# A state-space mixer's SiLU through a hyperbolic tangent of the halved value, on eight cores

## The chip, the cores and the metric

The kernel runs on one Trainium2 chip, on 8 of its cores. Every core runs the same program on its own share of the data, and the cores do not wait for each other in the stage that this text is about. The time is the device time in microseconds (us) of the slowest core. The engines of a core are TensorE (PE, with its weight loads as PEld), VectorE (DVE), ScalarE (ACT), GpSimd (POOL) and SyncE (SP, which issues the DMAs). Each works through its own queue in order, and they meet at semaphores.

## What is computed

Two layers: a Mamba-2 style mixer with a quantized feed-forward network, then a linear attention with memories and a mixture of experts. The change touches the mixer alone:

```
xBC = xBCzA[..., :CONV_DIM]                 # 1536 channels: x 512, B 512, C 512
z   = xBCzA[..., CONV_DIM:CONV_DIM+D_INNER] # 512 channels
xBC = silu(conv1d(xBC, 4 taps) + conv1d_bias)
dt  = softplus(A_log);  x_in = x / dt
y   = chunked scan of (x_in * dt, -dt, B, C) in chunks of 128 tokens
yf  = y + D * x_in
out = (yf * silu(z + z_bias)) @ out_proj_w.T
```

silu(v) is v / (1 + exp(-v)), which is the same as h * (1 + tanh(h)) with h = v / 2.

## The kernel before

A core handles 2048 tokens of the mixer. The channels lie on the 128 partitions. The projection is made in 64 tiles of 128 channels by 512 tokens: four groups of tokens, with 16 tiles in each. Tiles 0 to 11 of a group (CONV = 12) go through the convolution into the ring `xbc`, tiles 12 to 15 are the gate z and go into `gate`. The scan runs over 16 chunks of 128 tokens, and each chunk is cut into four units. A unit is the decay matrix of 16 of the 64 heads. So there are 64 units, and every engine runs the same Python loop `body` over n from -16 to 71. q is the chunk within a group of four and s (0 to 3) the unit in its chunk, so that "s = 3" below is the last unit of a chunk.

What each engine does in the body of unit n:

- **PE** makes the decay exponents of unit n+2 (L507, `decays`), multiplies the decayed matrices of unit n with x (L368), makes projection tile n+18 (L74 to L76, `make_tiles`) and in some units the token sums (L555, L561), the scores (L517), the state products (L528, L538), the transposes (L345, L439, L446, L471) and, at s = 3, the output product. The two banks of `ps_proj` alternate, so tile n+18 waits until tile n+16 has been read.
- **ACT** copies the turned result out of PSUM (`turned_y`, L641), at s = 0 copies `x_blocks` (L653) and takes the exponential of the sums (L624), takes the exponential of unit n+2 (L619), copies the scores (`cb`, L667), and starts tile n+18 (L688 for a convolved tile, L698 for a gate tile). At s = 3, in units 3, 7, ..., 47, it then takes the SiLU of four tiles in one batch (L735), those numbered n+13 to n+16.
- **DVE** adds the other three taps of the convolution of tile n+17 (three instructions of L896), assembles y (L996), at s = 0 scales x and y (L919, L931, L938), at s = 2 and s = 3 updates the state (L983, which multiplies the state in place by a row of `sums`, and L987), and at s = 3 adds the residual (L976, after the first tap), takes the reciprocal of the time steps of the chunk after next (L962), and scales the output from the state (`tmp`, L967).
- **POOL** multiplies the decay matrices of unit n+1 by the scores (L808, two instructions), at s = 2 makes `yg_lo` (L820), at s = 0 adds `tmp` to y (L825), and at s = 3 multiplies the reciprocals by the D row (L828).

Gate tiles need no taps. DVE has therefore no L896 in the units n = 11 to 14, 27 to 30 and 43 to 46, and none from 47 on. Tiles end with unit 45, and the last batch of SiLU is in unit 47.

## Time and profile before

| | |
|---|---|
| median of 3 runs | 731.45 us (730.88 to 748.21) |
| time of the profiled execution | 731.65 us |
| its span on the slowest core, core 4 | 729.9 us |
| spans of all cores | 716.5 to 729.9 us |
| busy, share of the span | PE 86%, DVE 67%, ACT 52%, POOL 46% |
| mixer's 64 units on core 4 | from about 68 to 387 us |

The rows of the trace are of core 4. A row of the timeline gives the start in us, the duration in us, the engine, the line, the operation, the tile written and the tiles read, how many instructions it merges, and in brackets how long the engine had been idle and whose work ended that. The granted clock (PEclk) is a share of full speed: 1.00 is 2.4 GHz and 0.50 is 1.2 GHz.

### The profile page before, as it was taken

Reading aid. Unit: us, or ns where it says so; the run is one execution under the profiler, and the core shown is the slowest. Engines: PE = TensorE matmul, PEld = TensorE weight load, DVE = VectorE, ACT = ScalarE, POOL = GpSimd, SP = SyncE. Lnnn points to the kernel's source line nnn. Section 1 sums busy time; section 2 is a strip of 40 time slices with the busy share of each in tenths; the row PEclk is TensorE's granted clock in tenths of the full one; section 3 lists DMA queues with packets and bytes.
Section 4 is the critical chain, followed back from the end, with each engine's and each line's share of the span. In section 5 each row is a group of like instructions: output and inputs, shape, how many; then the busy total and the mean of one; then the engine's idle time right before and its main releaser. Section 6 shows DMA issues by size and latency. Waiting matters only on the chain. (4 is left out here: it accounts for less than half of the span.)

```text
span 729.9 us, 15166 instructions; the slowest of 8 cores (716.5 to 729.9 us)
## 1 busy us (share of the span) xinstructions
PE 629.4 (86%) x5752; PEld 505.2 (69%) x5752; DVE 487.9 (67%) x1042; ACT 379.6 (52%) x659; POOL 333.7 (46%) x301
## 2 busy tenths in 40 slices
PE   5889999999999999989894599987997978689994
PEld 4767676666677766767663478876896766668883
DVE  2885878489754888443633688865998668655556
ACT  3693777878776778764431254423784501251320
POOL 3764857657554775665763300001643416222231
PEclk9996999999999999976867799997998989999998
DMA  8200100000000000040000500005241000000000
GB/s 250 94 20 5 36 13 13 14 10 10 13 14 14 13 15 14 6 143 13 15 18 1 192 0 1 1 1 165 87 131 32 2 2 0 3 2 0 1 1 29
DMA packets 32184, 25.47 MB, mean 35 GB/s; under 512 B 16248, under 2 KB 27828, under 8 KB 32112
## 3 DMA queue, kind: packets, MB, share of 16 engines
q1 hardware_dynamic: 30496, 22.90, 10.7%
q10 hardware_dynamic: 1616, 1.61, 0.7%
q8 instruction: 46, 0.75, 0.4%
q14 instruction: 26, 0.21, 0.1%
HBM read 23.18 MB, written 1.31 MB: 34 GB/s over the span
## 5 line engine op out<-in xcount | busy, mean ns | idle before, releaser
L808 POOL TENSOR_TENSOR mix_decay<-mix_decay,mix_cb 128x512 f32<-128x512 f32 x128 | 160.7, 1280 | 36.4 <-ACT mix_cb L667 21.6
L896 DVE SCALAR_TENSOR_TENSOR mix_xbc<-mix_ps_proj,keep_small,mix_xbc 128x512 f32<-128x512 f32 x144 | 107.7, 750 | 12.2 <-ACT mix_xbc L688 8.7
L619 ACT ACTIVATE mix_decay<-mix_ps_decay 128x1024 f32<-128x1024 f32 x64 | 65.8, 1028 | 45.7 <-PE mix_ps_decay L507 45.6
L74 PE MATMUL mix_ps_proj<-keep_x_hi,keep_w_hi 128*128 128x512 f32 x120 | 56.5, 471 | 7.7 <-DVE mix_xbc L896 4.3
L983 DVE TENSOR_TENSOR mix_state<-mix_state,mix_sums 128x256 f32<-128x256 f32 x32 | 28.5, 891 | 48.7 <-PE mix_ps_off L528 48.7
L368 PE MATMUL mix_ps_misc<-mix_decay,mix_x_blocks 128*32 128x128 f32 x1024 | 43.7, 291 | 14.3 <-POOL mix_decay L808 9.3
L688 ACT ACTIVATE mix_xbc<-mix_ps_proj,keep_small 128x512 f32<-128x512 f32 x48 | 37.4, 778 | 33.0 <-PE mix_ps_proj L76 33.0
L76 PE MATMUL mix_ps_proj<-keep_x_hi,keep_w_lo 128*128 128x512 f32 x120 | 49.4, 412 | 0.0
L2168 POOL TENSOR_TENSOR moe_h_lo<-moe_h,moe_h_hi 128x512 fp32r<-128x512 f32 (+1 forms) x20 | 22.3, 1124 | 59.2 <-ACT moe_h_hi L2144 59.2
L996 DVE TENSOR_TENSOR mix_y<-mix_y,mix_ps_diag 64x128 f32<-64x128 f32 x128 | 36.4, 284 | 19.3 <-PE mix_ps_diag L471 16.3
L75 PE MATMUL mix_ps_proj<-keep_x_lo,keep_w_hi 128*128 128x512 f32 x120 | 49.2, 410 | 0.0
L528 PE MATMUL mix_ps_off<-mix_state,mix_xbc 64*64 64x64 f32 x512 | 47.6, 240 | 0.0
L368 PEld LDWEIGHTS mix_ps_misc<-mix_decay,mix_x_blocks 128*32 128x32 f32 x1024 | 25.7, 113 | 31.2 <-issue 18.2
L528 PEld LDWEIGHTS mix_ps_off<-mix_state,mix_xbc 64*64 64x64 f32 x512 | 39.3, 150 | 7.7 <-issue 7.5
L507 PE MATMUL mix_ps_decay<-keep_mov,keep_stat 94*128 94x512 bf16 x128 | 41.6, 409 | 2.7 <-ACT mix_decay L619 2.7
L1421 POOL COPY sum_v_ones<-sum_before_own 128x16 f32<-128x16 f32 x12 | 5.1, 435 | 81.0 <-DMA sum_before_own<-before_own 78.8
L828 POOL TENSOR_TENSOR mix_d_over_dt<-mix_d_over_dt,keep_d_row 128x64 f32<-128x64 f32 x16 | 5.2, 323 | 72.9 <-DVE mix_d_over_dt L962 72.9
L74 PEld LDWEIGHTS mix_ps_proj<-keep_x_hi,keep_w_hi 128*128 128x128 f32 x120 | 23.7, 197 | 19.3 <-DVE mix_xbc L896 6.8
L641 ACT ACTIVATE mix_turned_y<-mix_ps_misc 128x256 f32<-128x256 f32 x64 | 24.4, 381 | 22.5 <-PE mix_ps_misc L368 21.5
L2134 ACT ACTIVATE moe_sil<-moe_ps_g 128x512 f32<-128x512 f32 x17 | 10.2, 599 | 49.5 <-PE moe_ps_g L76 49.5
L1413 POOL TENSOR_TENSOR experts_gu_lo<-sum_gu_raw,experts_gu_hi 128x512 fp32r<-128x512 f32 x17 | 24.2, 1424 | 24.8 <-ACT experts_d_hi L1383 24.8
L1155 ACT ACTIVATE ffn_sig<-ffn_ps_gate 128x512 f32<-128x512 f32 x24 | 14.4, 598 | 39.4 <-PE ffn_ps_up L1107 39.4
(447 smaller groups left out, 1884.7 us busy)
## 6 DMA issues: line engine op xcount, KB each, us to landing
sum_gu_raw<-w_gate_up SPq DMA_DIRECT2D x8, 512.0 KB, 3.7
keep_mov<-parts_scratch SPq DMA_DIRECT2D x192, 4.0 KB
all_u<-x_groups SPq DMA_DIRECT2D x4, 512.0 KB, 10.5
mix_xbc<-w_proj SPq DMA_DIRECT2D x4, 512.0 KB, 11.2
mix_x_res<-x SPq DMA_DIRECT2D x16, 128.0 KB, 2.1
sum_d_raw<-w_down SPq DMA_DIRECT2D x8, 256.0 KB, 4.0
keep_stat<-parts_scratch SPq DMA_DIRECT2D x96, 8.0 KB
mix_xbc<-w1T SPq DMA_DIRECT2D x1, 768.0 KB, 5.4
```

The costliest lines, as they stand in the source:

```text
L74: nc.tensor.matmul(out, l_hi, r_hi, start=first, stop=False)
L75: nc.tensor.matmul(out, l_hi, r_lo, start=False, stop=False)
L76: return nc.tensor.matmul(out, l_lo, r_hi, start=False, stop=last)
L368: mm = nc.tensor.matmul(stage[32 * k:32 * k + 32, t * P:(t + 1) * P], x_blocks[:, q % 2, h:h + 2].rearrange("z h b p -> z (h b p)"), decay ...
L507: mm = nc.tensor.matmul(ps_decay[:, t, :], stat[:, k, g, :], mov[:, k, g * 512:(g + 1) * 512], start=True, stop=True)
L528: mm = nc.tensor.matmul(out[:, cols], xbc[rows, 8 + k, toks], state[rows, k], start=True, stop=True)
L619: nc.scalar.activation(decay[:, unit % 2], ps_decay[:], ACT.Exp).then_inc(exp_done, 1)
L688: nc.scalar.activation(xbc[:, j, at:at + GROUP], projected, ACT.Identity, bias=conv_b[:, j:j + 1], scale=conv_w[:, j, 0:1]).then_inc(begun, 1)
L808: mm = nc.gpsimd.tensor_tensor(d4[:, t], d4[:, t], cb[:, sc % 2, g:g + 1, :].broadcast_to([P, 8, Q]), ALU.mult)
L896: mm = nc.vector.scalar_tensor_tensor(to, ps_proj[:, tile % 2], conv_w[:, j, 3 - d:4 - d], to, ALU.mult, ALU.add)
L983: nc.vector.tensor_tensor(st, st, el.broadcast_to([P, 4, 8, HP]), ALU.mult).then_inc(state_ready, 1)
L996: nc.vector.tensor_tensor(to, to, pairs[Q * a:Q * a + Q, :, a, blk, :], ALU.add).then_inc(assembled, 1)
```

## The change

Four parts, all in `mixer_phase`.

1. The convolution weights, its bias and the gate's bias are halved once (`halves`, one DVE instruction at the start), and the gate's projection is scaled by 0.5, so that `xbc` and `gate` hold h = v/2. The 12 tiles of the first group still take SiLU on ACT, now with a scale of 2 (and the first group's gate is unchanged).
2. For the other 48 tiles the batch of SiLU is gone. Unit n of 0 to 47 ends on ACT with one Tanh of tile n+16 into one of two slots of `tanhs`.
3. Unit n of 1 to 48 gets one new DVE instruction, L961 of the changed kernel: `(tanhs + 1) * h`, tile n+15, in place. Both of its tensors lie in SBUF. ACT's Tanh waits until the slot is free, by a count on `final`.
4. On POOL the product of the reciprocals with the D row moves from s = 3 to the next chunk's s = 0, behind the product of unit n+1 and ahead of the addition of `tmp`.

```diff
+        tanhs = b.sb("tanhs", [P, 2, GROUP])
+        halves = b.sb("halves", [P, 5 * CONV + 4])
...
-            tile = n + AHEAD - 5
-            return (tile, tile + 4) if tile % 4 == 0 and tile < UNITS else (0, 0)
...
                         nc.scalar.activation(gate[:, g % 2, z], projected, ACT.Identity,
-                                             bias=z_b[:, z:z + 1]).then_inc(gate_read, 1)
+                                             bias=half_z_b[:, z:z + 1], scale=0.5).then_inc(gate_read, 1)
...
                 for tile in range(*silus_of(n)):
+                    act.wait_ge(conv_read, tile + 1)
+                    nc.scalar.activation(half_of(tile), half_of(tile), ACT.Silu, scale=2.0).then_inc(final, 1)
+                if 0 <= n < UNITS - 16:
+                    tile = n + 16
                     g, j = tile // 16, tile % 16
                     if j < CONV:
                         act.wait_ge(conv_read, CONV * g + j + 1)
-                        at = g % 2 * GROUP
-                        half = xbc[:, j, at:at + GROUP]
                     else:
                         act.wait_ge(gate_read, 4 * g + j - CONV + 1)
-                        half = gate[:, g % 2, j - CONV]
-                    nc.scalar.activation(half, half, ACT.Silu).then_inc(final, 1)
+                    if n >= 2:
+                        act.wait_ge(final, finished(g, j - 1))
+                    nc.scalar.activation(tanhs[:, tile % 2], half_of(tile), ACT.Tanh).then_inc(tanh_ready, 1)
...
+            def d_row_times(c):
+                pool.wait_ge(inverse_ready, c + 1)
+                nc.gpsimd.tensor_tensor(d_over_dt[:, c % 2], d_over_dt[:, c % 2], keep["d_row"][:], ALU.mult).then_inc(d_ready, 1)
...
+                if inside(i, 4, q + 1, CHUNKS) and s == 0 and c >= 0:
+                    d_row_times(c + 1)
                 if inside(i, 4, q, CHUNKS) and s == 0:
                     sl = q % 2
...
-                if inside(i, 4, q + 2, CHUNKS) and s == 3:
-                    pool.wait_ge(inverse_ready, c + 3)
-                    nc.gpsimd.tensor_tensor(d_over_dt[:, q % 2], d_over_dt[:, q % 2], keep["d_row"][:], ALU.mult).then_inc(d_ready, 1)
...
+            v.wait_ge(small_in, 16)
+            nc.vector.tensor_scalar(halves[:], small[:], 0.5, None, ALU.mult).then_inc(halves_ready, 1)
...
+                if 1 <= n < UNITS - 15:
+
+                    tile = n + 15
+                    v.wait_ge(tanh_ready, n)
+                    nc.vector.scalar_tensor_tensor(half_of(tile), tanhs[:, tile % 2], 1.0, half_of(tile), ALU.add, ALU.mult).then_inc(final, 1)
```

ACT's queue around the end of a chunk, before: the end of unit 7 (s = 3) and the start of unit 8.

```order
L619 ACTIVATE mix_decay<-mix_ps_decay 128x1024
L688 ACTIVATE mix_xbc<-mix_ps_proj,keep_small 128x512
L735 ACT_TABLE_LOAD
L735 ACTIVATE mix_xbc<-mix_xbc 128x512 x4
L641 ACTIVATE mix_turned_y<-mix_ps_misc 128x256
L653 ACTIVATE mix_x_blocks<-mix_ps_turn 64x64x8 x2
L624 ACT_TABLE_LOAD
L624 ACTIVATE mix_sums<-mix_ps_misc 128x192
```

The same place after the change:

```order
L624 ACTIVATE mix_decay<-mix_ps_decay 128x1024
L694 ACTIVATE mix_xbc<-mix_ps_proj,mix_halves 128x512
L744 ACTIVATE mix_tanhs<-mix_xbc 128x512
L647 ACTIVATE mix_turned_y<-mix_ps_misc 128x256
L659 ACTIVATE mix_x_blocks<-mix_ps_turn 64x64x8 x2
L629 ACTIVATE mix_sums<-mix_ps_misc 128x192
L624 ACTIVATE mix_decay<-mix_ps_decay 128x1024
L694 ACTIVATE mix_xbc<-mix_ps_proj,mix_halves 128x512
L744 ACTIVATE mix_tanhs<-mix_xbc 128x512
L647 ACTIVATE mix_turned_y<-mix_ps_misc 128x256
```

Two table loads and four SiLUs have become one Tanh, and each later unit has its own Tanh, between the start of its tile and the next unit's `turned_y`. Over the whole program ACT has 33 table loads before and 9 after.

DVE's queue over the second half of a chunk (units 6 and 7), before:

```order
L996 TENSOR_TENSOR mix_y<-mix_y,mix_ps_diag 64x16x8 x4
L983 TENSOR_TENSOR mix_state<-mix_state,mix_sums 128x256
L987 TENSOR_TENSOR mix_state<-mix_state,mix_ps_turn 128x256
L896 SCALAR_TENSOR_TENSOR mix_xbc<-mix_ps_proj,keep_small,mix_xbc 128x512 x3
L983 TENSOR_TENSOR mix_state<-mix_state,mix_sums 128x256
L987 TENSOR_TENSOR mix_state<-mix_state,mix_ps_turn 128x256
L896 SCALAR_TENSOR_TENSOR mix_xbc<-mix_ps_proj,keep_small,mix_xbc 128x512
L976 TENSOR_TENSOR all_u<-mix_ps_misc,mix_x_res 128x256
L896 SCALAR_TENSOR_TENSOR mix_xbc<-mix_ps_proj,keep_small,mix_xbc 128x512 x2
L962 RECIPROCAL mix_d_over_dt<-keep_dt 128x64
```

The same after the change (L1005 and L1009 are the state update, L913 the taps, L998 the residual):

```order
L1018 TENSOR_TENSOR mix_y<-mix_y,mix_ps_diag 64x16x8 x4
L1005 TENSOR_TENSOR mix_state<-mix_state,mix_sums 128x256
L1009 TENSOR_TENSOR mix_state<-mix_state,mix_ps_turn 128x256
L913 SCALAR_TENSOR_TENSOR mix_xbc<-mix_ps_proj,mix_halves,mix_xbc 128x512 x3
L961 SCALAR_TENSOR_TENSOR mix_xbc<-mix_tanhs,mix_xbc 128x512
L1005 TENSOR_TENSOR mix_state<-mix_state,mix_sums 128x256
L1009 TENSOR_TENSOR mix_state<-mix_state,mix_ps_turn 128x256
L913 SCALAR_TENSOR_TENSOR mix_xbc<-mix_ps_proj,mix_halves,mix_xbc 128x512
L998 TENSOR_TENSOR all_u<-mix_ps_misc,mix_x_res 128x256
L913 SCALAR_TENSOR_TENSOR mix_xbc<-mix_ps_proj,mix_halves,mix_xbc 128x512 x2
L961 SCALAR_TENSOR_TENSOR mix_xbc<-mix_tanhs,mix_xbc 128x512
L984 RECIPROCAL mix_d_over_dt<-keep_dt 128x64
```

Each unit has one more instruction, behind its taps and at s = 3 ahead of the reciprocal.

POOL's queue from the end of one chunk to the middle of the next, before:

```order
L820 TENSOR_TENSOR mix_yg_lo<-mix_yg,mix_yg_hi 128x512
L808 TENSOR_TENSOR mix_decay<-mix_decay,mix_cb 128x512 x2
L828 TENSOR_TENSOR mix_d_over_dt<-mix_d_over_dt,keep_d_row 128x64
L808 TENSOR_TENSOR mix_decay<-mix_decay,mix_cb 128x512 x2
L825 TENSOR_TENSOR mix_y<-mix_y,mix_tmp 128x512
L808 TENSOR_TENSOR mix_decay<-mix_decay,mix_cb 128x512 x4
```

and after:

```order
L833 TENSOR_TENSOR mix_yg_lo<-mix_yg,mix_yg_hi 128x512
L821 TENSOR_TENSOR mix_decay<-mix_decay,mix_cb 128x512 x4
L787 TENSOR_TENSOR mix_d_over_dt<-mix_d_over_dt,keep_d_row 128x64
L840 TENSOR_TENSOR mix_y<-mix_y,mix_tmp 128x512
L821 TENSOR_TENSOR mix_decay<-mix_decay,mix_cb 128x512 x4
```

The product of the chunk's second unit no longer stands behind the wait for DVE's reciprocal.

## Rows read from the trace of the kernel before

**Rows 1.** The profile page, its first line: the profiled execution's span.
```profile
span 729.9 us, 15166 instructions; the slowest of 8 cores (716.5 to 729.9 us)
```

**Rows 2.** Stages: length, then busy us of PE, PEld, DVE, ACT, POOL; PEclk, DMA.
```profile
246.00:267.00 21.00, 19.30 (x248) 14.81 (x243) 17.09 (x34) 15.98 (x26) 12.91 (x12) 1.00 0.06 13
120.00:141.00 21.00, 19.57 (x248) 14.92 (x248) 10.86 (x26) 15.82 (x27) 13.01 (x12) 1.00 0.06 13
323.00:343.00 20.00, 19.50 (x193) 14.41 (x186) 7.12 (x21) 7.24 (x13) 10.66 (x10) 0.56 0.06 14
```

**Rows 3.** Groups by line: count, busy us, mean ns of one, idle before.
```profile
L735 ACT ACTIVATE mix_xbc<-mix_xbc 128x512 f32<-128x512 f32 x48 | 26.4, 620 | 0.1
L735 ACT ACT_TABLE_LOAD x13 | 16.7, 1283 | 0.2
L624 ACT ACT_TABLE_LOAD x12 | 15.4, 1283 | 0.2
...
L896 DVE SCALAR_TENSOR_TENSOR mix_xbc<-mix_ps_proj,keep_small,mix_xbc 128x512 f32<-128x512 f32 x144 | 107.7, 750 | 12.2 <-ACT mix_xbc L688 8.7
```

**Rows 4.** Timeline of ACT at the start of a chunk.
```profile
170.32 1.28 ACT L735 ACT_TABLE_LOAD   x1
...
175.19 1.28 ACT L624 ACT_TABLE_LOAD   x1
...
178.27 0.39 ACT L641 ACTIVATE mix_turned_y<-mix_ps_misc 128x256 f32<-128x256 f32 x1
```

**Rows 5.** Timeline of PE over the same stretch.
```profile
174.94 0.42 PE L561 MATMUL mix_ps_misc<-keep_dt,keep_sum_masks 128*64 128x32 f32 x8
...
176.91 0.65 PE L368 MATMUL mix_ps_misc<-mix_decay,mix_x_blocks 128*32 128x128 f32 x16 [0.75 <-POOL mix_decay L808]
...
178.72 0.68 PE L517 MATMUL mix_ps_misc<-mix_xbc 64*64 64x64 f32 x16 [0.33 <-ACT mix_turned_y L641]
```

**Rows 6.** Timeline of DVE in the second half of that chunk.
```profile
183.62 1.19 DVE L983 TENSOR_TENSOR mix_state<-mix_state,mix_sums 128x256 f32<-128x256 f32 x1 [0.70 <-PE mix_ps_off L528]
...
185.26 2.32 DVE L896 SCALAR_TENSOR_TENSOR mix_xbc<-mix_ps_proj,keep_small,mix_xbc 128x512 f32<-128x512 f32 x3
...
188.52 0.42 DVE L983 TENSOR_TENSOR mix_state<-mix_state,mix_sums 128x256 f32<-128x256 f32 x1 [0.79 <-PE mix_ps_off L528]
...
191.86 0.42 DVE L976 TENSOR_TENSOR all_u<-mix_ps_misc,mix_x_res 128x256 f32<-128x256 f32 x1 [1.72 <-PE mix_ps_misc L76]
```

**Rows 7.** Timeline of PE: the start of the chunk's last projection tile.
```profile
188.67 0.59 PE L74 MATMUL mix_ps_proj<-keep_x_hi,keep_w_hi 128*128 128x512 f32 x1
```

**Rows 8.** Timeline of POOL over the same chunk.
```profile
177.80 5.00 POOL L808 TENSOR_TENSOR mix_decay<-mix_decay,mix_cb 128x512 f32<-128x512 f32 x4 [0.32 <-ACT mix_decay L619]
183.27 1.27 POOL L820 TENSOR_TENSOR mix_yg_lo<-mix_yg,mix_yg_hi 128x512 fp32r<-128x512 f32 x1 [0.47 <-ACT mix_yg_hi L645]
185.60 2.52 POOL L808 TENSOR_TENSOR mix_decay<-mix_decay,mix_cb 128x512 f32<-128x512 f32 x2 [1.07 <-ACT mix_cb L667]
194.27 0.33 POOL L828 TENSOR_TENSOR mix_d_over_dt<-mix_d_over_dt,keep_d_row 128x64 f32<-128x64 f32 x1 [6.14 <-DVE mix_d_over_dt L962]
```

**Rows 9.** Timeline of DVE in a later stage: an instruction with both tensors in SBUF.
```profile
518.52 0.68 DVE L1448 SCALAR_TENSOR_TENSOR sum_phi<-sum_e,sum_r 128x512 f32<-128x512 f32 x1
...
522.15 1.76 DVE L1448 SCALAR_TENSOR_TENSOR sum_phi<-sum_e,sum_r 128x512 f32<-128x512 f32 x1
```

**Rows 10.** Timeline of POOL beside the second of these.
```profile
521.93 1.43 POOL L1413 TENSOR_TENSOR experts_gu_lo<-sum_gu_raw,experts_gu_hi 128x512 fp32r<-128x512 f32 x1 [0.43 <-ACT experts_d_hi L1383]
```

**Rows 11.** Timeline of PE at the last batch of SiLU.
```profile
319.72 0.66 PE L555 MATMUL mix_ps_misc<-keep_dt,keep_sum_masks 128*128 128x64 f32 x4 [1.86 <-ACT mix_turned_y L641]
```

**Rows 12.** Timeline of POOL: L828 in the last chunks, one per chunk.
```profile
317.20 0.32 POOL L828 TENSOR_TENSOR mix_d_over_dt<-mix_d_over_dt,keep_d_row 128x64 f32<-128x64 f32 x1 [2.37 <-DVE mix_d_over_dt L962]
...
341.04 0.32 POOL L828 TENSOR_TENSOR mix_d_over_dt<-mix_d_over_dt,keep_d_row 128x64 f32<-128x64 f32 x1 [5.48 <-DVE mix_d_over_dt L962]
...
358.17 0.32 POOL L828 TENSOR_TENSOR mix_d_over_dt<-mix_d_over_dt,keep_d_row 128x64 f32<-128x64 f32 x1 [4.09 <-DVE mix_d_over_dt L962]
```

More of the change, by code:

```diff
@@ L161, in mixer_phase @@
          du_ready, bt_done, btok_ready, cb_done, cb_ready, off_done, st_done, state_ready, reset_ready, off_read,
-         y_ready, yt_done, gated, yg_hi_ready, yg_lo_ready, out_done, bn_done, stat_done, stage_done, stage_read, out_read, off_half, inverse_ready, d_ready, mags_ready, mags_done, limits_ready) = (b.sem(n) for n in (
+         y_ready, yt_done, gated, yg_hi_ready, yg_lo_ready, out_done, bn_done, stat_done, stage_done, stage_read, out_read, off_half, inverse_ready, halves_ready, tanh_ready, d_ready, mags_ready, mags_done, limits_ready) = (b.sem(n) for n in (
             "init x_hi_ready x_lo_ready proj_done begun conv_read gate_read wrapped taps final bias_set "
@@ L182, in mixer_phase @@
         small = keep["small"]
-        conv_w = small[:, 0:4 * CONV].rearrange("p (t k) -> p t k", k=4)
-        conv_b, z_b = small[:, 4 * CONV:5 * CONV], small[:, 5 * CONV:5 * CONV + 4]
+        conv_w = halves[:, 0:4 * CONV].rearrange("p (t k) -> p t k", k=4)
+        conv_b, half_z_b = halves[:, 4 * CONV:5 * CONV], halves[:, 5 * CONV:5 * CONV + 4]
+        z_b = small[:, 5 * CONV:5 * CONV + 4]
         ident, sum_masks, mov, stat = (keep[n] for n in ("ident", "sum_masks", "mov", "stat"))
@@ L240, in silus_of, with half_of @@
         def silus_of(n):
-            if n < 0:
-                return {-8: (0, 2), -7: (2, 4), -6: (4, 7), -5: (7, 9), -4: (9, 12)}.get(n, (0, 0))
-            tile = n + AHEAD - 5
-            return (tile, tile + 4) if tile % 4 == 0 and tile < UNITS else (0, 0)
+            return {-8: (0, 2), -7: (2, 4), -6: (4, 7), -5: (7, 9), -4: (9, 12)}.get(n, (0, 0))
+        def half_of(tile):
+            g, j = tile // 16, tile % 16
+            return xbc[:, j, g % 2 * GROUP:(g % 2 + 1) * GROUP] if j < CONV else gate[:, g % 2, j - CONV]
         def finished(g, count):
@@ L631, in _ @@
             act.wait_ge(small_in, 16)
+            act.wait_ge(halves_ready, 1)
             act.wait_ge(init, 6)
```

6 lines of the change are left out of this document (4 added, 2 removed).

## The prediction

> **What bounds the kernel now.** I read the table of stages first. In a chunk whose units all have a convolved tile, PE is busy for 19.30 of 21 us, at full granted clock, against 17.09 for DVE, 15.98 for ACT and 12.91 for POOL [rows 2]. Such a chunk takes 20.9 us, and PE sets it. DVE is close behind: it has about 3.9 us of idle time in the chunk. In a chunk with gate tiles DVE is busy for only 10.86 us [rows 2], and there it has 10 us to spare. So the mixer has two kinds of chunk. Of the twelve in which PE makes tiles, chunks 0 to 2 of each group of four (nine in all) have taps in their first three units, and chunk 3 (three in all) has almost none. The remaining four chunks at the end have no tiles and no SiLU.
>
> The timelines of one chunk show where PE's 1.6 us of idle time are. Most stand behind the batch of SiLU: the second unit's L368 waits 0.75 us for POOL's product, and L517 waits 0.33 us for ACT's `turned_y` [rows 5]. ACT's two table loads lie just ahead of that [rows 4]. POOL had waited 6.14 us for DVE's reciprocal (L828), and the late product stood behind that wait [rows 8]. Elsewhere in the mixer POOL's idle time holds up nobody. DVE's idle time in the second half of the chunk is made of three waits for PE: 0.70, 0.79 and 1.72 us [rows 6]. These three, with what is left of the 3.9, are all that can absorb new work on DVE.
>
> **Removed on ACT.** 12 loads at L735 (13 less the one of the first batch, which stays) and 12 at L624, each 1.283 us [rows 3]: 24 x 1.283 = 30.8 us of ACT. ACT itself is no bound, so only what PE waits for counts. The Tanh has no row. Its nearest is the SiLU of the same tile, 620 ns [rows 3], and I take that; even at 1.0 us ACT would have 16 - 2.6 + 1.5 = 15 us in a chunk of 21. The load ahead of the sums (1.28) goes, and one Tanh (0.62) now stands between it and the `turned_y` for which L517 waits: a gain of 0.66. The sums cannot begin before PE's L561 ends, at 175.36, where the load ended at 176.47 [rows 4, 5], so 0.17 of it is lost. That leaves **0.5 us per chunk**. It cannot be less than 0 or more than PE's whole idle time, 1.6 us.
>
> The Trainium skill (ScalarE: Activation LUTs, What ACT_TABLE_LOAD costs) adds a drain of about 1.38 us to each switch. By its figure 24 switches would give ACT an estimated 64 us; the trace shows the next activation directly behind a load, so I go by 1.283.
>
> **Moved on POOL.** The product of the second unit no longer waits for the reciprocal. It can start as soon as its exponential is there, which takes away the 0.75 us of L368. But the same PE stretch then waits for `turned_y`, so this is worth nothing beyond the 0.5 above. The D row product (0.33 us, [rows 8]) now comes behind it; DVE needs it only at the scaling of y, behind the assembly and three taps of the next unit, and the addition of `tmp` comes earlier than before, not later. If that cover were gone, DVE would wait for one of POOL's products, 1.3 us per instruction.
>
> **Added on DVE.** One instruction per unit, 48 in all, 512 columns, both tensors in SBUF. Its price has a row: 0.68 us where POOL is idle [rows 9]. Issued back to back I count 0.64 us. Four per chunk are 2.6 us, or 17.1 + 2.6 = 19.7 of 20.9. By busy time alone it fits.
>
> It also has a second price. The same instruction took 1.76 us where a POOL instruction had begun 0.22 us earlier and ran for 1.43 us [rows 9, 10]: it ended 0.55 us behind POOL's end, so it had not begun before POOL was done. L983, which also reads two SBUF tensors, takes 0.42 us with POOL idle and 1.19 us at 183.62, where POOL's L820 runs from 183.27 to 184.54 [rows 6, 8]. L896 reads one tensor from PSUM and stays at 750 ns [rows 3]. So each new instruction that meets a running POOL instruction waits up to 1.27 us. The Trainium skill (SBUF — State Buffer, Who interferes with whom) says this as a rule: a DVE instruction with two SBUF inputs and a GpSimd instruction that reads SBUF exclude each other for a whole instruction. By that rule, the trace agrees.
>
> Where do the four fall? The one at s = 3 comes while POOL waits for the reciprocal: no lock. The one at s = 0 falls among POOL's four products (177.80 to 182.80), and the one at s = 1 near L820 [rows 8]. The one at s = 2 falls between products. Two in each chunk are therefore exposed, each for 0 to 1.27 us; I take the middle, 0.64.
>
> **What this does to a full chunk.** Follow DVE to the end of the taps of the third unit, for which PE waits with the last tile:
>
> - three new instructions have passed (s = 3 of the chunk before, s = 0, s = 1): +1.9
> - two locks: +1.3 (0 to 2.5)
> - the wait of 0.70 ahead of L983 is swallowed [rows 6]: -0.7
> - the lock of L983 itself, 0.77 now, moves: I take +0.3 (-0.77 to +0.5)
>
> DVE ends those taps 2.8 us later. Now they end at 185.26 + 2.23 = 187.5, and PE begins its tile at 188.67 [rows 6, 7], a slack of 1.2. PE is late by 2.8 - 1.2 = **+1.6 us**, and from there everything up to the residual moves along, since the residual waits for PE (1.72, [rows 6]) and the next tile waits for the taps behind it. The 0.5 us of ACT does not help, since PE only reaches the wait sooner. Bounds: without locks 1.9 - 0.7 - 0.77 = 0.4, under the slack, so the chunk gains 0.5; with every lock at its full length 1.9 + 2.5 - 0.7 + 0.5 - 1.2 = +3.0.
>
> **The sum**, against the profiled execution's own 731.65 us (span 729.9, [rows 1]), which is the median of 731.45 but for 0.2:
>
> - nine full chunks x 1.6: +14.4 (-4.5 to +27)
> - three gate chunks x 0.5: -1.5 (-4.8 to 0)
> - the last batch, in unit 47: PE waited 1.86 us for `turned_y` behind it [rows 11]. It keeps the usual 0.3: -1.5
> - the clock behind that wait. The granted clock was 0.56 over the 20 us that follow, that is, mostly 1.2 GHz [rows 2], and that chunk took 341.04 - 317.20 = 23.84 us where the next took 17.13 [rows 12]. With the idle time gone the clock may stay at 2.4 GHz. That is worth 0 to 6.7 us on core 4; I take half: -3.4
> - the one DVE instruction for the halves, before the first tile, beside loads and DMAs: 0
>
> 14.4 - 1.5 - 1.5 - 3.4 = +8.0. **Forecast: 740 us**, 1.1% slower, within the 2% that a measurement of this kernel can tell from no change.
>
> **The rivals.**
>
> *The new instructions fit (0.18).* POOL has shifted too, and the locks fall into gaps. Each chunk then gains 0.5: 12 x 0.5 + 1.5 + 3.4 = 11 us, or about 721; with some locks up to 735. For it: 8 us of POOL's chunk are idle. Against it: at s = 0 four products run back to back.
>
> *Faster by over 2% (0.12).* The same, and PE's idle time of 1.6 us per chunk goes entirely: 12 x 1.6 + 1.5 + 6.7 = 27 us, or 704. It decides from 14.6 us of gain on. Against it: `turned_y` still stands behind a Tanh.
>
> *Slower by over 2%: the new stalls lower the clock (0.25).* A full chunk would have one gap of about 2 us on PE, as long as the 1.86 us behind which the clock fell [rows 11]. A chunk at half clock costs 6.7 us [rows 12]. One such chunk over my sum passes the bound (746.1), two give 753; locks at their full length alone give 731.65 + 27 - 6.4 = 752.
>
> *The tables are loaded anyway (under 0.01).* If exp and tanh did not share a table, 48 units would add 96 loads, 123 us. In the compiled order of the change no load stands in the loop, so I leave it out of the chances.
>
> **How the numbers follow.** Forecast case, 735 to 746: 0.45. Fits: 0.18. Faster by over 2% (under 716.8): 0.12. Slower by over 2% (over 746.1): 0.25. Within 2%: 0.45 + 0.18 = 0.63. The range from 722 to 756 leaves out nearly all of the fast case and the end of the slow one; the forecast case's own range is 735 to 746.
>
> **What would show it.** In the profile after: 9 table loads on ACT and Tanh near 0.62; POOL's wait ahead of the D row product short and the product of the second unit earlier; L961 near 0.68 at least and over 1.0 us in the mean, with maxima near 1.9; DVE busy over 20 us in a full chunk; a full chunk at 22 to 23 us and a gate chunk under 20.9; PE waiting for DVE at the third and fourth unit instead of for POOL and ACT at the second; and the stretch after the last Tanh at a clock above 0.56. I am wrong if the full chunk stays at or under 20.9 us, which would mean that the locks or the slack were misjudged.

## The result: 1.3% slower, and the profile of the changed kernel

The changed kernel takes 1.013 times the time of the kernel before (95% interval 1.0081 to 1.018). In some executions of any of these kernels the cores of one die run at a lower clock and take some per cent longer; the ratios leave these out. The profiled execution took 743.39 us, of which 741.6 are the span, against 731.65 and 729.9 before [rows 1]. Rows are of a run's slowest core, which is core 5 here, except where the text names another.

The head of the page, the changed kernel:

```profile
span 741.6 us, 15238 instructions; the slowest of 8 cores (727.2 to 741.6 us)
## 1 busy us (share of the span) xinstructions
PE 632.5 (85%) x5752; PEld 506.4 (68%) x5752; DVE 534.5 (72%) x1091; ACT 348.1 (47%) x635; POOL 342.3 (46%) x301
```

The groups by line, for the same lines as in [rows 3] and for the new ones (columns: busy us, mean ns of one, idle before and who ended it):

```profile
L744 ACT ACTIVATE mix_tanhs<-mix_xbc 128x512 f32<-128x512 f32 x36 | 22.6, 628 | 0.0
L624 ACT ACT_TABLE_LOAD x1 | 1.3, 1283 | 0.0
...
L961 DVE SCALAR_TENSOR_TENSOR mix_xbc<-mix_tanhs,mix_xbc 128x512 f32<-128x512 f32 x36 | 40.4, 1123 | 0.0
L961 DVE SCALAR_TENSOR_TENSOR mix_gate<-mix_tanhs,mix_gate 128x512 f32<-128x512 f32 x12 | 13.2, 1098 | 0.0
L1005 DVE TENSOR_TENSOR mix_state<-mix_state,mix_sums 128x256 f32<-128x256 f32 x32 | 26.7, 835 | 29.0 <-PE mix_ps_off L533 28.7
```

The loads are gone (L624 keeps one of twelve, nine are left in the program) and the tanh costs what the SiLU did. The product on DVE is the surprise in size: 48 instructions take 53.6 us, 1.12 us each, where alone they would take 0.68 (the shortest of them here).

The stages that answer to [rows 2], a full chunk, the last 8 us of that chunk, and the first chunk without tiles (length, busy us of PE, PEld, DVE, ACT, POOL; granted clock as a share of 2.4 GHz, DMA):

```profile
204.00:227.00 23.00, 20.48 (x224) 15.38 (x228) 19.71 (x37) 12.88 (x23) 13.36 (x11) 0.93 0.05 11
219.00:227.00 8.00, 7.47 (x64) 6.03 (x68) 5.16 (x12) 2.27 (x4) 2.54 (x2) 0.79 0.03 4
341.00:356.00 15.00, 13.16 (x204) 9.90 (x204) 9.34 (x24) 8.03 (x15) 13.26 (x12) 1.00 0.09 18
```

Now what PE waits for. First the kernel before (lines 528, 368, 471, 517 and 446 are there what 533, 373, 476, 522 and 451 are in the changed one), then the changed kernel:

```profile
L528 PE MATMUL mix_ps_off<-mix_state,mix_xbc 64*64 64x64 f32 x512 | 47.6, 240 | 0.0
L368 PE MATMUL mix_ps_misc<-mix_decay,mix_x_blocks 128*32 128x128 f32 x1024 | 43.7, 291 | 14.3 <-POOL mix_decay L808 9.3 <-issue 4.8
L471 PE MATMUL mix_ps_diag<-keep_ident,mix_turned_y 128*128 128x128 f32 x128 | 26.5, 291 | 0.6 <-ACT mix_turned_y L641 0.6
L517 PE MATMUL mix_ps_misc<-mix_xbc 64*64 64x64 f32 x512 | 24.1, 239 | 5.1 <-ACT mix_turned_y L641 3.7 <-DVE mix_xbc L855 1.4
...
L446 PE MATMUL mix_ps_off<-keep_ident,mix_y 128*128 128x128 f32 x64 | 11.4, 305 | 5.1 <-DVE mix_y L996 5.1
```

```profile
L533 PE MATMUL mix_ps_off<-mix_state,mix_xbc 64*64 64x64 f32 x512 | 46.0, 235 | 6.3 <-DVE mix_state L1009 6.3
L373 PE MATMUL mix_ps_misc<-mix_decay,mix_x_blocks 128*32 128x128 f32 x1024 | 41.7, 281 | 5.5 <-POOL mix_decay L821 3.5 <-issue 1.8
L476 PE MATMUL mix_ps_diag<-keep_ident,mix_turned_y 128*128 128x128 f32 x128 | 26.4, 290 | 5.7 <-DVE mix_y L1018 5.1 <-ACT mix_turned_y L647 0.6
L522 PE MATMUL mix_ps_misc<-mix_xbc 64*64 64x64 f32 x512 | 22.7, 229 | 9.1 <-ACT mix_turned_y L647 7.7 <-DVE mix_xbc L872 1.4
...
L451 PE MATMUL mix_ps_off<-keep_ident,mix_y 128*128 128x128 f32 x64 | 10.5, 286 | 9.5 <-DVE mix_y L1018 9.5
```

The idle time ahead of L368 (L373), mostly a wait for POOL, went from 14.3 to 5.5 us, while that for `turned_y` grew from 3.7 to 7.7. In its place PE also waits for DVE at two lines where it never did: L476, which overwrites `ps_diag` once the assembly (L1018) has read it, and L533, which needs the state that L1009 has updated. Together 11.4 us. A third wait for the assembly, at L451 at the start of a chunk, was there before and went from 5.1 to 9.5 us.

One such place, in a full chunk. DVE, POOL and PE, starts and lengths in us:

```profile
210.82 1.34 DVE L961 SCALAR_TENSOR_TENSOR mix_xbc<-mix_tanhs,mix_xbc 128x512 f32<-128x512 f32 x1
212.08 2.31 DVE L913 SCALAR_TENSOR_TENSOR mix_xbc<-mix_ps_proj,mix_halves,mix_xbc 128x512 f32<-128x512 f32 x3
214.31 1.74 DVE L961 SCALAR_TENSOR_TENSOR mix_xbc<-mix_tanhs,mix_xbc 128x512 f32<-128x512 f32 x1
...
216.30 1.22 DVE L1018 TENSOR_TENSOR mix_y<-mix_y,mix_ps_diag 64x128 f32<-64x128 f32 x4
217.55 1.40 DVE L1005 TENSOR_TENSOR mix_state<-mix_state,mix_sums 128x256 f32<-128x256 f32 x1
219.05 0.42 DVE L1009 TENSOR_TENSOR mix_state<-mix_state,mix_ps_turn 128x256 f32<-128x256 f32 x1
```

```profile
214.23 1.26 POOL L833 TENSOR_TENSOR mix_yg_lo<-mix_yg,mix_yg_hi 128x512 fp32r<-128x512 f32 x1 [0.94 <-ACT mix_yg_hi L651]
216.15 2.52 POOL L821 TENSOR_TENSOR mix_decay<-mix_decay,mix_cb 128x512 f32<-128x512 f32 x2 [0.66 <-ACT mix_cb L673]
```

```profile
217.58 0.44 PE L476 MATMUL mix_ps_diag<-keep_ident,mix_turned_y 128*128 128x128 f32 x2 [0.70 <-DVE mix_y L1018]
...
219.53 0.50 PE L533 MATMUL mix_ps_off<-mix_state,mix_xbc 64*64 64x64 f32 x5 [0.94 <-DVE mix_state L1009]
...
221.76 0.91 PE L74 MATMUL mix_ps_proj<-keep_x_hi,keep_w_hi 128*128 128x512 f32 x1
```

Read it from the left. The second unit's L961 begins to count at 214.31; POOL's L833 had begun at 214.23 and ends at 215.49; L961 ends at 216.05, 0.56 us behind that end. So it stood still for some 1.1 us of its 1.74. Behind it the assembly is late, and PE waits 0.70 us. Now L1005 falls into POOL's next product (216.15 to 218.67) and takes 1.40 us instead of 0.42, and PE waits another 0.94 us. (The first instruction of the extract, the first unit's L961, took 1.34 us beside POOL's decay products; those of the third and fourth unit ran at 0.68.) A projection matmul, 0.50 us elsewhere in the chunk, then takes 0.91: the granted clock of the last 8 us of the chunk is 0.79.

**Where the time is.** On every core DVE takes its reciprocal (L962 before, L984 after) once in a chunk, at the same place of its queue in all the kernels. From the second of its 16 starts on they cut the mixer in 14 intervals: nine full chunks, three gate chunks (the fourth, eighth and twelfth) and two of the four chunks at the end that have no tiles ("last two"). POOL's D row product follows the reciprocal. It is no good mark across these kernels: at its new place it can stand behind another product of POOL, and where the first full chunk begins it starts 2.3 us later behind the reciprocal than at its old one. Three of its starts at the end of the changed kernel, which answer to [rows 12]:

```profile
340.38 0.31 POOL L787 TENSOR_TENSOR mix_d_over_dt<-mix_d_over_dt,keep_d_row 128x64 f32<-128x64 f32 x1
355.45 0.31 POOL L787 TENSOR_TENSOR mix_d_over_dt<-mix_d_over_dt,keep_d_row 128x64 f32<-128x64 f32 x1
370.93 0.32 POOL L787 TENSOR_TENSOR mix_d_over_dt<-mix_d_over_dt,keep_d_row 128x64 f32<-128x64 f32 x1 [0.39 <-DVE mix_d_over_dt L984]
```

The sums of the intervals, each the mean over the eight cores, with all the kernels of this study (us; the labels are explained below):

```
kernel              nine full   three gate   last two   all 14   span of the slowest core
before                187.2        63.6        38.2      289.0      729.9
after                 206.3        64.6        31.1      302.0      741.6
drow_only             185.8        63.4        38.1      287.3      728.9
tanh_only             195.0        64.8        38.1      297.8      739.2
stt_tiny              181.6        59.6        31.1      272.3      711.8
half_width            184.7        60.4        31.1      276.2      715.9
nolock_before         187.0        63.2        36.1      286.4      728.0
nolock_after          181.5        60.9        30.6      273.0      715.9
regroup               209.1        70.3        32.5      312.0      751.6
deferred              187.6        62.1        30.7      280.3      722.7
second_only           187.1        62.0        31.6      280.7      722.3
deferred_mixed        187.9        61.5        31.5      281.0      719.0
deferred_drow_old     189.1        64.7        32.6      286.4      728.5
```

All 14 grew by 13.0 us: full chunks +19.1 (2.1 each), gate chunks +1.0, the last two -7.1. The interval ahead of them is 1.6 us shorter (19.8 to 18.2), so the mixer lost 11.4 us, close to the 11.7 us of the span.

The 19.1 us of the full chunks have two halves. PE's idle time in them grew from 15.8 to 24.6 us, by 8.8. Its busy time grew from 171.3 to 181.7 us, by 10.4, for nearly the same matmuls, while the mean granted clock of these chunks fell from 0.99 to 0.95 (all means over the cores). So beside 8.8 us of waits stand 10.4 us of longer matmuls. That the waits are what lowers the clock is argued and not shown by itself: in `second_only`, without the two new waits, PE's idle time falls to 13.6 us and its busy time to 173.5. In the last two chunks it is the other way round: 6.2 of the 7.1 us gained are busy time of PE, and the granted clock went from 0.74 and 0.99 to 1.00 in both.

### The profile page after: what moved, and what is told of

It is laid out like the page before. It is cut to its first block and busy times, and to the rows that moved or that the text cites. A ratio compares the mean times of both kernels' runs of the same rounds, so it can differ in the third digit from the quotient of the medians.

```text
span 741.6 us, 15238 instructions; the slowest of 8 cores (727.2 to 741.6 us)
## 1 busy us (share of the span) xinstructions
PE 632.5 (85%) x5752; PEld 506.4 (68%) x5752; DVE 534.5 (72%) x1091; ACT 348.1 (47%) x635; POOL 342.3 (46%) x301
## 3 DMA queue, kind: packets, MB, share of 16 engines
q10 hardware_dynamic: 1616, 1.61, 0.8%
## 5 line engine op out<-in xcount | busy, mean ns | idle before, releaser
L821 POOL TENSOR_TENSOR mix_decay<-mix_decay,mix_cb 128x512 f32<-128x512 f32 x128 | 170.1, 1353 | 71.6 <-ACT mix_decay L624 57.3
L913 DVE SCALAR_TENSOR_TENSOR mix_xbc<-mix_ps_proj,mix_halves,mix_xbc 128x512 f32<-128x512 f32 x144 | 107.6, 749 | 11.8 <-ACT mix_xbc L694 8.2
L624 ACT ACTIVATE mix_decay<-mix_ps_decay 128x1024 f32<-128x1024 f32 x64 | 65.8, 1028 | 45.7 <-PE mix_ps_decay L512 45.0
L74 PE MATMUL mix_ps_proj<-keep_x_hi,keep_w_hi 128*128 128x512 f32 x120 | 60.3, 502 | 8.7 <-DVE mix_xbc L913 5.6
L694 ACT ACTIVATE mix_xbc<-mix_ps_proj,mix_halves 128x512 f32<-128x512 f32 x48 | 37.5, 781 | 36.4 <-PE mix_ps_proj L76 36.4
L75 PE MATMUL mix_ps_proj<-keep_x_lo,keep_w_hi 128*128 128x512 f32 x120 | 52.1, 434 | 0.0
L76 PE MATMUL mix_ps_proj<-keep_x_hi,keep_w_lo 128*128 128x512 f32 x120 | 52.0, 433 | 0.0
L533 PE MATMUL mix_ps_off<-mix_state,mix_xbc 64*64 64x64 f32 x512 | 46.0, 235 | 6.3 <-DVE mix_state L1009 6.3
L1005 DVE TENSOR_TENSOR mix_state<-mix_state,mix_sums 128x256 f32<-128x256 f32 x32 | 26.7, 835 | 29.0 <-PE mix_ps_off L533 28.7
L533 PEld LDWEIGHTS mix_ps_off<-mix_state,mix_xbc 64*64 64x64 f32 x512 | 37.6, 145 | 13.7 <-DVE mix_state L1009 8.4
L373 PE MATMUL mix_ps_misc<-mix_decay,mix_x_blocks 128*32 128x128 f32 x1024 | 41.7, 281 | 5.5 <-POOL mix_decay L821 3.5
L1018 DVE TENSOR_TENSOR mix_y<-mix_y,mix_ps_diag 64x128 f32<-64x128 f32 x128 | 36.2, 283 | 13.4 <-PE mix_ps_diag L476 10.4
L647 ACT ACTIVATE mix_turned_y<-mix_ps_misc 128x256 f32<-128x256 f32 x64 | 24.6, 385 | 41.9 <-PE mix_ps_misc L373 41.8
L961 DVE SCALAR_TENSOR_TENSOR mix_xbc<-mix_tanhs,mix_xbc 128x512 f32<-128x512 f32 x36 | 40.4, 1123 | 0.0
L373 PEld LDWEIGHTS mix_ps_misc<-mix_decay,mix_x_blocks 128*32 128x32 f32 x1024 | 24.5, 109 | 21.6 <-issue 15.6
L522 PEld LDWEIGHTS mix_ps_misc<-mix_xbc 64*64 64x64 f32 x512 | 18.3, 138 | 23.1 <-ACT mix_turned_y L647 14.9
## 6 DMA issues: line engine op xcount, KB each, us to landing
mix_xbc<-w_proj SPq DMA_DIRECT2D x4, 512.0 KB, 11.7
```

Of the source, the lines that this page charges most:

```text
L74: nc.tensor.matmul(out, l_hi, r_hi, start=first, stop=False)
L75: nc.tensor.matmul(out, l_hi, r_lo, start=False, stop=False)
L76: return nc.tensor.matmul(out, l_lo, r_hi, start=False, stop=last)
L373: mm = nc.tensor.matmul(stage[32 * k:32 * k + 32, t * P:(t + 1) * P], x_blocks[:, q % 2, h:h + 2].rearrange("z h b p -> z (h b p)"), decay ...
L533: mm = nc.tensor.matmul(out[:, cols], xbc[rows, 8 + k, toks], state[rows, k], start=True, stop=True)
L624: nc.scalar.activation(decay[:, unit % 2], ps_decay[:], ACT.Exp).then_inc(exp_done, 1)
```

## The experiments

**The two halves of the change.** `drow_only` is the kernel before with nothing but POOL's D row product moved; `tanh_only` is the changed kernel with that product at its old place.

```diff
+                if inside(i, 4, q + 1, CHUNKS) and s == 0 and c >= 0:
+                    d_row_times(c + 1)
...
-                if inside(i, 4, q + 2, CHUNKS) and s == 3:
-                    pool.wait_ge(inverse_ready, c + 3)
-                    nc.gpsimd.tensor_tensor(d_over_dt[:, q % 2], d_over_dt[:, q % 2], keep["d_row"][:], ALU.mult).then_inc(d_ready, 1)
```

> The kernel before with POOL's D row product moved alone; SiLU and its table loads stay. If the added DVE work is what costs (theory A), nothing here costs: the full chunk stays at 20.9 us or falls by up to 0.5 (the wait of L517 for turned_y, behind two table loads, stays), and the tail chunks fall from about 17.1 us to about 15.1, since there POOL's product is the late piece: 3 x 2 = 6 us, about 725 us. Rival B (the moved product, starting earlier, meets more DVE instructions and that is the cost): full chunks over 21.5 us and 735 us or more.

> The changed kernel with POOL's D row product back at the end of the chunk. Theory A: full chunks at 22.6 us or more as after the change, tail chunks at 17 us as before, about 743 + 6 = 749 us. Rival B: full chunks at or under 20.9 us and 725 us or less.

Measured: `drow_only` 727.54 us, ratio to before 0.9945 (0.9916 to 0.9973). `tanh_only` 743.38 us, ratio 1.0172 (1.0137 to 1.0207); its L956 (the same product as L961) has a mean of 1.09 us. The first is 2.5 us over what was expected, the second 5.6 us under it.

The move alone is a small gain, and the tanh is the loss. But the table shows that the two do not add up stage by stage. Put on top of the tanh, the move lengthens the nine full chunks by 11.3 us (195.0 to 206.3) and shortens the last two by 7.0 (38.1 to 31.1); on the kernel before it does neither (-1.4 and -0.1). With the instructions in this order the gain at the end needs both halves. It does not need the move as such: `deferred_drow_old` below has the product at its old place and takes 32.6 us there. The 11.3 us in the full chunks I put down to timing, and the second unit of a full chunk in `tanh_only` (core 5) shows how:

```profile
254.82 0.78 DVE L956 SCALAR_TENSOR_TENSOR mix_xbc<-mix_tanhs,mix_xbc 128x512 f32<-128x512 f32 x1
```

```profile
253.77 1.28 POOL L817 TENSOR_TENSOR mix_decay<-mix_decay,mix_cb 128x512 f32<-128x512 f32 x1
255.00 1.75 POOL L829 TENSOR_TENSOR mix_yg_lo<-mix_yg,mix_yg_hi 128x512 fp32r<-128x512 f32 x1
```

There POOL is still busy with the products that had queued behind the reciprocal, DVE comes 0.18 us ahead of L829, and POOL loses: its product takes 1.75 us, DVE's 0.78. In the changed kernel POOL is 0.08 us ahead and DVE loses. It is so each time and no chance: on that core the two meet in eight chunks of the changed kernel, L833 is ahead by 0.06 to 0.20 us in all of them, and L961 takes 1.61 to 1.76 us.

**What the instruction on DVE costs in all.** `stt_tiny` runs L961 on 4 of its 512 columns and leaves the rest of SiLU's product out; `half_width` runs it on 256.

```diff
-                    nc.vector.scalar_tensor_tensor(half_of(tile), tanhs[:, tile % 2], 1.0, half_of(tile), ALU.add, ALU.mult).then_inc(final, 1)
+                    nc.vector.scalar_tensor_tensor(half_of(tile)[:, 0:256], tanhs[:, tile % 2, 0:256], 1.0, half_of(tile)[:, 0:256], ALU.add, ALU.mult).then_inc(final, 1)
```

> The changed kernel with the new DVE instruction on 4 columns in place of 512 (most of the SiLU's second half is left out, its waits and its place stay). Theory A: its free price falls from 0.68 to about 0.15 us, but a lock is paid whatever the size: mean near 0.5 us, full chunks near 21.0 us, about 728 us. Rival C (it is ACT's Tanh and the semaphores around it that cost): full chunks stay at 22.5 us, 740 us or more.

> The changed kernel with the SiLU product of L961 on 256 of its 512 columns (leaves the other half of the product out). Lock theory: its own work falls by about 0.27 us and its waits for POOL stay, so the mean goes from 1.11 to about 0.8 us and the maxima stay above 1.5 us; the span falls by about half of what the run on 4 columns gave, to 725 to 732 us. Rival (its price is proportional to its work): the mean halves to 0.55 us.

```profile
L961 DVE SCALAR_TENSOR_TENSOR mix_xbc<-mix_tanhs,mix_xbc 128x4 f32<-128x4 f32 x36 | 15.8, 440 | 0.0
```

```profile
L961 DVE SCALAR_TENSOR_TENSOR mix_xbc<-mix_tanhs,mix_xbc 128x256 f32<-128x256 f32 x36 | 26.8, 743 | 0.0
L961 DVE SCALAR_TENSOR_TENSOR mix_gate<-mix_tanhs,mix_gate 128x256 f32<-128x256 f32 x12 | 10.8, 897 | 0.0
```

`stt_tiny` has a span of 711.8 us and a time of 713.63. (It was executed once, as were `half_width` and the two `nolock` kernels below.) The 728 expected missed by 14: the product costs 741.6 - 711.8 = 29.8 us, and everything else in the change gains 729.9 - 711.8 = 18.1 us at least. The shortest instruction on 4 columns takes 0.15 us. The mean of the 36 is 0.44, but one of them alone, near the start, took 4.83 us; all 48 have a mean of 0.38, and 0.29 without that one.

In `half_width` the 36 fell by 0.38 us each and the 48 from 53.6 to 37.6 us, a mean of 0.78 for 1.12. The shortest fell from 0.68 to 0.42, so the wait above it went from 0.44 to 0.37 us: the work was halved and the waits nearly stayed, against the rival of a price in proportion to the work (0.55). On 4 columns 0.23 are left (0.14 without the one of 4.83), so the waits are not free of the size either. The time expected was wrong: 16 us less on DVE gave 25.7 us of span (715.9), most of what 4 columns give. These three widths look like a step and not a slope: in `half_width` L476 and L533 have no wait for DVE.

**Whether POOL is the cause.** The decay product of POOL is replaced by memsets of about its length, which read nothing (this leaves the product of the decay with the scores out), in the kernel before and in the changed one.

```diff
+                    wait(pool, pad_done, n + 1)
+                    nc.gpsimd.memset(pad[:], 0.01).then_inc(pad_done, 1)
...
-                        mm = nc.gpsimd.tensor_tensor(d4[:, t], d4[:, t],
-                                                     cb[:, sc % 2, g:g + 1, :].broadcast_to([P, 8, Q]), ALU.mult)
+                        mm = nc.gpsimd.memset(decay[:, (m + 1) % 2, t], 0.01)
```

> The kernel before, with POOL's two decay products of a unit replaced by memsets (two of 512 columns and one of 1480 into a spare tile), so that POOL is about as long at work but reads no SBUF operand there; this leaves the product of the decay with the scores out. It is the base for the next run. Both theories: near the kernel before, span 715 to 732 us, a full chunk 20 to 21 us.

> The changed kernel with the same replacement (leaves the product of the decay with the scores out). Lock theory (a product on DVE and a product on POOL that lie side by side exclude each other): L961 falls to a mean of about 0.68 us and L1005 to about 0.42 us, maxima under 0.8 us, and the span comes within 4 us of the run without the change. Work theory (DVE simply has 48 more instructions in its way, at whatever length): L961 is short here too, but the span stays 10 us or more above the run without the change.

```profile
L963 DVE SCALAR_TENSOR_TENSOR mix_xbc<-mix_tanhs,mix_xbc 128x512 f32<-128x512 f32 x36 | 28.3, 786 | 0.0
L1007 DVE TENSOR_TENSOR mix_state<-mix_state,mix_sums 128x256 f32<-128x256 f32 x32 | 18.6, 580 | 30.7 <-PE mix_ps_off L535 30.5
```

With the same 48 instructions on DVE the changed kernel is now the faster one: 715.9 against 728.0 us of span. The difference between the two kernels moved from +11.7 to -12.1 us. The product's mean is 0.79 us and that of the state's first step 0.58 (0.84 in the changed kernel); what is left above 0.68 and 0.42 stands beside POOL's other products, which were kept. The expectation had put the two within 4 us of each other and was too cautious by 8. The memsets are 149 us long in all where the products are 170 (161 in the kernel before), so part of this could be a shorter POOL. Two numbers speak against it: the same replacement moved the kernel before by only 1.9 us, and `second_only` below is as fast as the kernel before in the full chunks with 171 us of products on POOL.

**A regrouping that lost.** `regroup` takes three of the four products out of the units and does them together in the fourth, between the first tap and the residual, with four tiles for the tanh.

```diff
+                        if d == 0 and s == 3:
+                            times_one_plus(range(n + 13, n + 16))
...
-                if 1 <= n < UNITS - 15:
...
+                if s == 0:
+                    times_one_plus([n + 15])
...
+            def times_one_plus(which):
+
+                for tile in which:
+                    if 16 <= tile < UNITS:
+                        v.wait_ge(tanh_ready, tile - 15)
+                        nc.vector.scalar_tensor_tensor(half_of(tile), tanhs[:, tile % 4], 1.0, half_of(tile), ALU.add, ALU.mult).then_inc(final, 1)
```

> The changed kernel with the new DVE instructions of the second, third and fourth unit of a chunk all standing in the fourth, behind the first tap and ahead of the residual, where DVE waits for PE's output product 1.7 us or more and POOL waits for an exponential; four slots for the tanh. Same work, same waits on ACT. Theory A (lock and place on DVE): two of three no longer delay the third unit's taps, locks are rare; mean of the instruction near 0.75 us, full chunks near 21 us, about 728 us. If only the amount of DVE work counted and not its place (rival D): full chunks stay at 22.5 us, 742 us.

```profile
L998 DVE SCALAR_TENSOR_TENSOR mix_xbc<-mix_tanhs,mix_xbc 128x512 f32<-128x512 f32 x36 | 42.6, 1225 | 0.0
```

```profile
L373 PE MATMUL mix_ps_misc<-mix_decay,mix_x_blocks 128*32 128x128 f32 x1024 | 43.8, 291 | 22.8 <-DVE all_u L1006 17.4 <-POOL mix_decay L821 3.2 <-issue 1.8
```

753.11 us, ratio 1.0297 (1.0267 to 1.0327), where 728 was expected. L998 (again the product) is even longer, because the fourth unit has a decay product of POOL too, and the row of three stands ahead of the residual (L1006), for which PE's next L373 waits: 17.4 us. My reading that DVE has room there was taken from its idle time, 1.72 us ahead of the residual [rows 6], and not from what waits behind it.

**A regrouping that won.** `deferred` holds back the products of a full chunk's first two units to behind the third unit's taps, with five tiles for the tanh; `second_only` holds back the second unit's alone, in every chunk. Both compute everything.

```diff
+            due = [n - 1, n] if n % 4 == 2 else ([] if n % 4 == 1 else [n])
...
-                if 1 <= n < UNITS - 15:
...
+                for tile in products_at(n):
+                    v.wait_ge(tanh_ready, tile - 15)
+                    nc.vector.scalar_tensor_tensor(half_of(tile), tanhs[:, tile % 5], 1.0, half_of(tile), ALU.add, ALU.mult).then_inc(final, 1)
```

> Complete computation: the changed kernel with the SiLU products of a full chunk's first two units held back to behind the third unit's taps, beside the third's own; the fourth's stays where it is, and there are five tiles for the tanh instead of two. Lock and place theory: the taps of the third unit come some 2 us earlier in a full chunk, its L961 run at 0.65 to 0.9 us, and the time is 722 to 732 us. Rival (DVE's total work decides, wherever it stands): the time stays at 740 to 746 us. Second rival: the products, now three in a row, meet the next POOL product and delay the read-out of the third unit (L1018), time over 740 us.

> Complete computation: the changed kernel with only the second unit's SiLU product held back to behind the third unit's taps, in every chunk; the first unit's stays where it is. In the changed kernel that product stood ahead of the assembly of y (L1018) and met POOL's product of yg_lo (L833) there. Theory (this one meeting makes the state update late and carries most of the loss): PE's waits for DVE's L1018 and L1009 (5.1 and 6.3 us) go to under 1 us, a full chunk falls by 1.5 us or more, the time is 724 to 732 us. Rival (both early products count alike): half of what holding back both gave, 732 to 736 us.

`deferred`: 724.03 us, ratio 0.9886 (0.9867 to 0.9906). `second_only`: ratio 0.9856 (0.9731 to 0.9981), span 722.3 us. The waits of PE in `second_only`, and the same place of DVE and POOL:

```profile
L538 PE MATMUL mix_ps_off<-mix_state,mix_xbc 64*64 64x64 f32 x512 | 45.9, 234 | 0.0
L481 PE MATMUL mix_ps_diag<-keep_ident,mix_turned_y 128*128 128x128 f32 x128 | 25.3, 280 | 0.6 <-ACT mix_turned_y L652 0.6
```

```profile
208.04 1.22 DVE L1021 TENSOR_TENSOR mix_y<-mix_y,mix_ps_diag 64x128 f32<-64x128 f32 x4
209.29 0.43 DVE L1008 TENSOR_TENSOR mix_state<-mix_state,mix_sums 128x256 f32<-128x256 f32 x1
...
212.39 1.28 DVE L964 SCALAR_TENSOR_TENSOR mix_xbc<-mix_tanhs,mix_xbc 128x512 f32<-128x512 f32 x2
```

```profile
207.65 1.27 POOL L838 TENSOR_TENSOR mix_yg_lo<-mix_yg,mix_yg_hi 128x512 fp32r<-128x512 f32 x1 [0.97 <-ACT mix_yg_hi L656]
209.57 2.53 POOL L826 TENSOR_TENSOR mix_decay<-mix_decay,mix_cb 128x512 f32<-128x512 f32 x2 [0.65 <-ACT mix_cb L678]
```

`second_only` has three executions behind its ratio, 720 to 724 us. The state's first step (L1008) now starts 0.28 us ahead of POOL's product, takes 0.43 us, and the held products run at 0.64 us in POOL's pause. Both new waits of PE for DVE are gone (the one for the assembly at the start of a chunk is still 8.2 us), the granted clock over this chunk is 1.00 where it was 0.93 (the row at the end of this part), and the nine full chunks fall from 206.3 to 187.1 us. That is where the kernel before had them (187.2); what `second_only` gains over it lies in the gate chunks and the last two. Holding back one instruction of four was enough; the first unit's, held back too, adds nothing in the intervals (280.3 against 280.7). So the product as such is not what the full chunks cannot bear, but its place ahead of the assembly, where it meets L833 and pushes L1005 into the product behind that.

```profile
205.00:226.00 21.00, 19.66 (x246) 15.17 (x248) 15.74 (x33) 13.58 (x25) 14.46 (x12) 1.00 0.06 13
```

**Two refinements.** `deferred_drow_old` is `deferred` with the D row product at its old place. `deferred_mixed` is `second_only` with the first unit's product held back too, in the two full chunks of a group that do not follow the gate chunk.

```diff
+            held = lambda unit: unit % 4 == 1 or unit % 4 == 0 and 4 <= unit % 16 < 12
```

> Complete computation: both early products of a full chunk held back as in the run deferred, but POOL's D row product at its old place in the fourth unit. Theory (the move of the D row product lengthened the full chunks only through the meeting of L833 with the SiLU product): the full chunks stay at 19.2 to 20.5 us here as well, but the last two chunks take 38 us as in tanh_only instead of 30, so the time is 728 to 734 us. Rival (the move itself costs the full chunks something): this run is faster than deferred, under 724 us.

> Complete computation: the second unit's product held back in every chunk, the first unit's only in the two full chunks of a group that do not follow the gate chunk. In the run deferred the chunk behind the gate chunk took 24.0 us, with an L961 of 2.9 us behind POOL's product for x_lo. Theory: that chunk falls to 22 us and the gate chunk to about 21, the rest is as in deferred; 718 to 723 us. Rival (a product held back only meets another of POOL's): no better than deferred, 724 us or more.

`deferred_drow_old`: 729.09 us, ratio 0.9945 (0.9899 to 0.9991), in the expected range. With the products held back the move of the D row product no longer costs the full chunks anything (189.1 at the old place, 187.6 at the new). The 38 us expected for the last two were wrong, though: 32.6, so without the move too most of the gain at the end is there once the products are held back. Why is open. `deferred_mixed`: 721.01 us, ratio 0.983 (0.9656 to 1.0005), intervals 281.0: not told apart from the other two. The chunk behind the gate chunk stayed at 23.7 us there, where 22 was expected, so what makes it long is not the place of the first product. The trace shows what does: the held products, which in this chunk meet POOL's product for x_lo.

```profile
166.01 4.38 DVE L967 SCALAR_TENSOR_TENSOR mix_xbc<-mix_tanhs,mix_xbc 128x512 f32<-128x512 f32 x2
```

```profile
165.74 2.40 POOL L791 TENSOR_TENSOR keep_x_lo<-all_u,keep_x_hi 128x1024 fp32r<-128x1024 f32 x1 [3.21 <-ACT keep_x_hi L619]
```

```profile
172.46 0.63 PE L358 MATMUL mix_ps_turn<-keep_ident,mix_xbc 128*128 128x128 f32 x4 [2.85 <-DVE mix_state L1015]
```

Two instructions of 0.68 us took 4.38, and PE then waited 2.85 us for the state. POOL makes x_lo in the third unit of the first chunk of a group, in the first two groups only; in the third group the same chunk takes 20.3 us.

`deferred` is the version whose gain is best established: four executions, 1.1% under the kernel before.

## Why the prediction was right, and where it was not

The forecast was 740 us with 722 to 756 around it; the profiled execution took 743. Its direction (slower, by less than 2%), its mechanism (the new instruction waits for POOL and makes DVE late at the third unit) and its place were right. That the number came so close is partly luck: the sum was +14.4 for the full chunks and -6.4 for the rest, and measured are +19.1 and -7.7 (+1.0, -7.1, and -1.6 ahead of the 14 intervals).

- **Removed on ACT, moved on POOL: 0.5 us a chunk, and nothing beyond. Too small.** Without the load of the product all that the rest of the change does is worth 18 us (`stt_tiny`), where my sum had 12 x 0.5 + 1.5 + 3.4 = 11. The move of the D row product, costed at nothing beyond that, gave 4 us alone. PE's idle time ahead of L373 fell by 8.8 us and the wait for `turned_y` at L522 grew by 4.0: the one did take the other's place, as written, but only by half. One row was read at the wrong place: the wait of 6.14 us for the reciprocal [rows 8] stands at 194.27, one chunk later. The wait ahead of the late product of 176.91 was 1.12 us:

```profile
173.44 0.32 POOL L828 TENSOR_TENSOR mix_d_over_dt<-mix_d_over_dt,keep_d_row 128x64 f32<-128x64 f32 x1 [1.12 <-DVE mix_d_over_dt L962]
```

- **The price of the product on DVE: 0.64 plus two locks of 0.64 in a chunk. Too small.** Two in a chunk are exposed, as written: at the place shown the four took 1.34, 1.74, 0.68 and 0.68 us, so the waits are 1.7 us in a chunk and not 1.3. `nolock_after` shows that they are waits for POOL. What two rows had shown [rows 9, 10] held. The Trainium skill (SBUF — State Buffer, Who interferes with whom) states it as a rule: a DVE instruction with two inputs in SBUF and a GpSimd instruction that reads SBUF exclude each other. By that rule, the trace agrees, with 1.74 us for 0.68 beside L833. Beside the second unit's product it was no lottery: L833 depends on DVE through ACT, so it comes up at the same point of each chunk, and cost 1.06 of the possible 1.27. I had spread 0 to 1.27 over it and taken the middle.
- **The slack of 1.2 us up to the third unit's taps. The step that failed.** The lock of L983 itself, +0.3, was about right there: L1005 took 1.40 us at the place shown against 1.19 before (in the mean of all 32 it even fell, 0.89 to 0.84). But I let PE notice DVE only at the taps. PE in fact noticed first at L476 and L533, the assembly and the state, which stand ahead of those taps: 11.4 us there, while its wait for the taps (L913) is 5.6 us in all, against 4.3 before. I had listed DVE's idle time there (0.70, waiting for PE) as a cushion but had not asked what PE does next with the result.
- **Full chunks +1.6 each, all of it lateness of DVE:** measured +2.1 (19.1 over nine, not 14.4), and of this only 1.0 is idle time of PE. The rest is matmuls that ran longer, at a mean granted clock of 0.95. For the full chunks I had the clock in a rival only, as a jump of 6.7 us in one chunk, and nothing of it in the sum. DVE was busy for 19.71 us of 23, a little under the 20 named.
- **Gate chunks -0.5 each. Wrong in sign:** +0.3 each (63.6 to 64.6). The meeting of L961 with POOL happens there as well (mean of the gate products 1.10 us). PE's idle time in them did not fall, 5.1 us before and after, and its busy time grew by 1.1. With the second unit's product held back they take 62.0.
- **Last batch and clock, -1.5 and -3.4:** the last two intervals gave -7.1 in the mean over the cores. Right in sign, too small. The stretch at a clock of 0.56 [rows 2] is gone: 1.00 over 341 to 356. I had credited this to the removed wait of ACT. `tanh_only` has no loads either and keeps 38.1 us there; `drow_only` has the move and keeps 38.1, with the clock still at 0.56 in the same stretch of its slowest core. In this order of instructions it takes the two together; with the products held back, the tanh alone nearly does (32.6).
- **The rivals.** That the products fit was refuted as the kernel stood, and is true once one of them has another place. Faster by over 2% did not come, and `stt_tiny`, without most of the product, still takes 714 us where that rival had 704. Slower by over 2% through the clock did not come: the clock did fall in full chunks (0.79 over 219 to 227, 10.4 us of busy time in all nine), but the last two chunks gave 6.2 back. The loads did stay away.
